# Cross-attention and expert layer: PSUM banks split four and two, buffers of turned weights in sets

**Profiler page.** How to read it: one execution, slowest core, us unless ns; L and a number is a source line. 1 busy time by engine, 2 the same in 40 slices (tenths; PEclk the granted TensorE clock), 3 DMA queues, 4 the chain that set the end, 5 groups by cost and what they waited for, 6 DMA issues and landing times.

```text
span 754.2 us, 14932 instructions
## 1 busy us (share of the span) xinstructions
PE 710.1 (94%) x5258; PEld 567.6 (75%) x5258; DVE 606.5 (80%) x1443; ACT 484.7 (64%) x821; POOL 236.6 (31%) x233
## 2 busy tenths in 40 slices
PE   7799999999999999998699998999999999999994
PEld 4455565666566656655488777999999999999994
DVE  6797897899789887974678857988888888888752
ACT  1587887878787898883213105666666666676652
POOL 7437605361354600004111011233333333333313
PEclk9899999999999999999899999999999999999998
DMA  8584535432451321002500017677777777776622
GB/s 264 142 256 113 141 125 133 102 113 48 144 154 47 93 58 28 30 1 85 196 0 29 29 42 262 218 201 211 214 200 200 208 209 200 210 206 196 168 43 29
DMA packets 78365, 100.82 MB, mean 134 GB/s; under 512 B 5728, under 2 KB 55264, under 8 KB 78304
## 3 DMA queue, kind: packets, MB, share of 16 engines
q1 hardware_dynamic: 72160, 91.65, 40.4%
q0 software_dynamic: 6144, 8.39, 6.4%
HBM read 82.20 MB, written 17.83 MB: 133 GB/s over the span
## 4 chain that ended last, share of the span: by engine, by line
PE 74%; DVE 9%; issue 4%; ACT 4%; DMA 4%; SPq 2%; POOL 1%; DVEq 0%; ACTq 0%
PE ps_t L1230 11%; PE ps_t L1309 7%; PE ps_u L1241 7%; PE ps_t L1310 7%; PE ps_t L1311 7%; PE ps_s L1212 5%; PE ps_s L1427 4%; PE ps_s L1429 4%; PE ps_s L1428 4%; PE ps_u L1309 2%; PE ps_u L1310 2%; PE ps_u L1311 2%; DMA ctx_sb<-in_ctxT 2%; PE ps_m L1263 2%; ACT sp L751 2%
## 5 line engine op out<-in xcount | busy, mean ns | idle before, releaser
L751 ACT ACTIVATE sp<-sp,mn 128x512 f32<-128x512 f32 x256 | 181.9, 725 | 36.8 <-DVE mn L907 35.7
L907 DVE CUSTOM_DVE_ANT_0 sp<-ps_s,am 128x512 f32<-128x512 f32 x256 | 172.2, 684 | 33.6 <-PE ps_s L1212 32.9
L1230 PEld LDWEIGHTS ps_t<-ident,sp 128*128 128x128 f32 x1024 | 121.6, 142 | 76.8 <-issue 41.2
L1230 PE MATMUL ps_t<-ident,sp 128*128 128x128 f32 x1024 | 157.0, 278 | 5.7 <-DVE pt L915 2.4
L1309 PE MATMUL ps_t<-x_hi,w_hi 128*128 128x256 f32 x384 | 110.6, 288 | 2.6 <-DVE x_lo L1148 2.6
L1310 PE MATMUL ps_t<-x_lo,w_hi 128*128 128x256 f32 x384 | 108.0, 281 | 0.0
L1311 PE MATMUL ps_t<-x_hi,w_lo 128*128 128x256 f32 x384 | 107.8, 281 | 0.0
L758 ACT ACTIVATE pt<-ps_t 128x512 f32<-128x512 f32 x160 | 95.0, 594 | 19.1 <-PE ps_u L1241 14.5
L722 POOL DMA_INDIRECT xg<-xn_rows,idx x32 | 38.0, 1187 | 209.6 <-DVE wt L1143 204.8
L1212 PE MATMUL ps_s<-ks,qs 96*128 96x512 bf16 x256 | 98.2, 386 | 4.1 <-DMA ks<-k_parts 4.0
L873 ACT ACTIVATE gl<-ps_t 128x256 f32<-128x256 f32 x96 | 36.8, 384 | 70.7 <-PE ps_t L1311 69.9
(11 more groups left out here) (229 smaller groups left out, 1459.9 us busy)
## 6 DMA issues: line engine op xcount, KB each, us to landing
raw<-in_WgT SPq DMA_DIRECT2D x32, 512.0 KB, 4.1
raw<-in_WuT SPq DMA_DIRECT2D x32, 512.0 KB, 3.7
wd<-in_WdT SPq DMA_DIRECT2D x32, 512.0 KB, 4.3
q_stacks<-parts SPq DMA_DIRECT2D x48, 128.0 KB
qs<-q_stacks SPq DMA_DIRECT2D x15, 384.0 KB, 4.5
mk<-in_mask SPq DMA_DIRECT2D x14, 256.0 KB, 6.2
k_parts<-parts SPq DMA_DIRECT2D x24, 128.0 KB
am<-in_adj SPq DMA_DIRECT2D x3, 1024.0 KB, 7.3
```

Of the source, the lines that this page charges most:

```text
L751: act.activation(sp[u % SP_RING][:, :], sp[u % SP_RING][:, :], ACT.Exp, bias=mn[:, u % SP_RING:u % SP_RING + 1], scale=-1.0).then_inc(s_ex ...
L907: dve.tensor_tensor_reduce(sp[u % SP_RING][:, :], ps_s[u % 3][:, :], am[b % 2][:, qt, :], 1.0, LARGEST, ALU.add, ALU.min, mn[:, u % SP_RIN ...
L1230: i = pe.transpose(ps_t[s % 3][:, P * qt:P * qt + P], sp[(4 * h + qt) % SP_RING][:, P * kt:P * kt + P], ident[:, :])
```

**Starting point.**

| what | value |
| --- | --- |
| time, median of 3 runs | 756.35 us (755.67 to 758.89) |
| the profiled execution's own time | 756.17 us |
| its span | 754.2 us |
| mean granted clock of TensorE, share of full speed | 0.986 |
| attention, first to last score | 21.3 to 335.2 us |
| TensorE busy, 100 to 200 us | 99.10 us |
| VectorE busy, 100 to 200 us | 88.08 us |
| ScalarE busy, 100 to 200 us | 83.60 us |

**Task.**

```python
x = x + xattn(layernorm(x), ctx, ctx, adj, mask, ...)   # B=4, S=512, E=256, H=16 heads, D=16
x = x + ffn(layernorm(x), ...)                          # 16 experts, top-k tokens each, and a shared MLP

scores = einsum('bhqd,bhkd->bhqk', Q, K) / sqrt(D) + adj
scores = where(mask == 0, -inf, scores)
weights = softmax(scores, axis=-1)
out = einsum('bhqk,bhkd->bhqd', weights, V)
```

**Change tried.** The banks `ps_s` become four and `ps_t` two, with the waits moved to match. The ring of 22 buffers `pt` becomes 20 buffers in five sets of four. A head takes a whole set, and the sets are given back by column of keys: the product of a group and a column frees the four buffers that it read, one from each head, and these form the next free set. The bank that `ps_t[2]` was for early jobs and for the expert stage is now `ps_s[3]`.

```diff
@@ -38,7 +38,7 @@
 BATCH_STEPS = 64
 QK_RING = 3
 SP_RING = 13
-PT_RING = 22
+PT_SETS = 5
 LAG = 7
 PV_AT, PV_EVERY = 5, 4
 BY_VECTOR = (1, 3, 6, 8, 12, 14)
@@ -159,8 +159,8 @@
         k_d = nc.dram_tensor("k_parts", [B, H, 3, DH, S], BF16, kind="Internal").ap()
         xn2_d = nc.dram_tensor("xn2_rows", [T, D], F32, kind="Internal").ap()
 
-        ps_s = [ctx.enter_context(nc.psum_tensor(f"ps_s{i}", [P, 512], F32)) for i in range(3)]
-        ps_t = [ctx.enter_context(nc.psum_tensor(f"ps_t{i}", [P, 512], F32)) for i in range(3)]
+        ps_s = [ctx.enter_context(nc.psum_tensor(f"ps_s{i}", [P, 512], F32)) for i in range(4)]
+        ps_t = [ctx.enter_context(nc.psum_tensor(f"ps_t{i}", [P, 512], F32)) for i in range(2)]
         ps_u = ctx.enter_context(nc.psum_tensor("ps_u", [P, 512], F32))
         ps_m = ctx.enter_context(nc.psum_tensor("ps_m", [P, 512], F32))
 
@@ -207,7 +207,7 @@
         va = [sb(f"va{i}", [P, QT, H, 32], F32, att) for i in range(2)]
         sp = [sb(f"sp{i}", [P, S], F32, att) for i in range(SP_RING)]
         mn = sb("mn", [P, SP_RING], F32, att)
-        pt = [sb(f"pt{i}", [P, S], F32, att) for i in range(PT_RING)]
+        pt = [sb(f"pt{i}", [P, S], F32, att) for i in range(4 * PT_SETS)]
 
         att.close()
 
@@ -322,7 +322,7 @@
 
 
         ps_i, ps_c, ps_d, ps_x = ps_s[0], ps_s[1], ps_s[2], ps_m
-        ps_g = [ps_t[0], ps_t[1], ps_t[2], ps_u]
+        ps_g = [ps_t[0], ps_t[1], ps_s[3], ps_u]
         ps_dn = [ps_d, ps_c]
 
         def out_half(e, ch):
@@ -411,9 +411,15 @@
         for s in range(LAG, UNITS + LAG):
             act_before.append(act_before[-1] + by_act(s))
 
-        def products_of(n):
-
-            return 4 * (n // 16) + n % 4 + 1
+        pt_place, pt_free_at = {}, {}
+        free_sets = [(list(range(4 * i, 4 * i + 4)), 0) for i in range(PT_SETS)]
+        for G in range(4 * B):
+            for h in range(4):
+                places, products = free_sets.pop(0)
+                for kt in range(4):
+                    pt_place[16 * G + 4 * h + kt], pt_free_at[16 * G + 4 * h + kt] = places[kt], products
+            for kt in range(4):
+                free_sets.append(([pt_place[16 * G + 4 * h + kt] for h in range(4)], 4 * G + kt + 1))
 
         def wait_moved(eng, s):
 
@@ -444,7 +450,7 @@
                      for t in (sp[SP_RING - 4], sp[SP_RING - 3])]
 
         def bank(j):
-            return (ps_m, ps_s[0], ps_s[1], ps_t[0], ps_t[1], ps_t[2], ps_u)[j.bank]
+            return (ps_m, ps_s[0], ps_s[1], ps_t[0], ps_t[1], ps_s[3], ps_u)[j.bank]
 
         block = ctx.enter_context(nc.Block())
 
@@ -753,9 +759,9 @@
             def move_pt(s):
                 act.wait_ge(s_tr, s - LAG + 1)
                 n = s - LAG
-                if n >= PT_RING:
-                    act.wait_ge(s_pv, products_of(n - PT_RING))
-                act.activation(pt[n % PT_RING][:, :], ps_t[s % 3][:, :], ACT.Copy).then_inc(s_eva, 1)
+                if pt_free_at[n]:
+                    act.wait_ge(s_pv, pt_free_at[n])
+                act.activation(pt[pt_place[n]][:, :], ps_t[s % 2][:, :], ACT.Copy).then_inc(s_eva, 1)
 
             def empty(j):
                 act.wait_ge(s_m, j.n + 1)
@@ -904,15 +910,15 @@
                     dve.wait_ge(*((s_am0, u - 1) if 2 <= u < QT else (s_am, QT * b + qt + 1 - 2 * (b > 0))))
                 if u >= SP_RING:
                     dve.wait_ge(s_tr, 4 * ((u - SP_RING) // 4 + 1))
-                dve.tensor_tensor_reduce(sp[u % SP_RING][:, :], ps_s[u % 3][:, :], am[b % 2][:, qt, :], 1.0, LARGEST,
+                dve.tensor_tensor_reduce(sp[u % SP_RING][:, :], ps_s[u % 4][:, :], am[b % 2][:, qt, :], 1.0, LARGEST,
                                          ALU.add, ALU.min, mn[:, u % SP_RING:u % SP_RING + 1]).then_inc(s_added, 1)
 
             def move_pt(s):
                 dve.wait_ge(s_tr, s - LAG + 1)
                 n = s - LAG
-                if n >= PT_RING:
-                    dve.wait_ge(s_pv, products_of(n - PT_RING))
-                dve.tensor_copy(pt[n % PT_RING][:, :], ps_t[s % 3][:, :]).then_inc(s_evd, 1)
+                if pt_free_at[n]:
+                    dve.wait_ge(s_pv, pt_free_at[n])
+                dve.tensor_copy(pt[pt_place[n]][:, :], ps_t[s % 2][:, :]).then_inc(s_evd, 1)
 
             def statistics(n, b, t):
                 if n:
@@ -1207,9 +1213,9 @@
                     wait_job(pe, "sq", 0, h)
                 if u == 4 * BY_TENSOR or (G and u % 16 == 0):
                     pe.wait_ge(s_qkin[G % QK_RING], 16 * 4 * (G // QK_RING + 1))
-                if u >= 3:
-                    pe.wait_ge(s_added, u - 2)
-                pe.matmul(ps_s[u % 3][:, :], qs[G % QK_RING][:, h, P * qt:P * qt + P], ks[G % QK_RING][:, h, :],
+                if u >= 4:
+                    pe.wait_ge(s_added, u - 3)
+                pe.matmul(ps_s[u % 4][:, :], qs[G % QK_RING][:, h, P * qt:P * qt + P], ks[G % QK_RING][:, h, :],
                           start=True, stop=True).then_inc(s_score, 1)
 
             scored = [0]
@@ -1224,10 +1230,10 @@
                 h, kt = (s - LAG) // 4, (s - LAG) % 4
                 if kt == 0:
                     pe.wait_ge(s_exp, 4 * h + 4)
-                if s - 3 >= LAG:
-                    wait_moved(pe, s - 3)
+                if s - 2 >= LAG:
+                    wait_moved(pe, s - 2)
                 for qt in range(QT):
-                    i = pe.transpose(ps_t[s % 3][:, P * qt:P * qt + P], sp[(4 * h + qt) % SP_RING][:, P * kt:P * kt + P], ident[:, :])
+                    i = pe.transpose(ps_t[s % 2][:, P * qt:P * qt + P], sp[(4 * h + qt) % SP_RING][:, P * kt:P * kt + P], ident[:, :])
                 i.then_inc(s_tr, 1)
 
             def pv(G, kt):
@@ -1238,7 +1244,7 @@
                 wait_moved(pe, 4 * (4 * G + 3) + LAG + kt)
                 b, g = G // 4, G % 4
                 for j in range(4):
-                    i = pe.matmul(ps_u[32 * j:32 * j + 32, :], va[b % 2][:, kt, 4 * g + j, :], pt[(16 * G + 4 * j + kt) % PT_RING][:, :],
+                    i = pe.matmul(ps_u[32 * j:32 * j + 32, :], va[b % 2][:, kt, 4 * g + j, :], pt[pt_place[16 * G + 4 * j + kt]][:, :],
                                   start=(kt == 0), stop=(kt == 3))
                 i.then_inc(s_pv, 1)
```

**Outcome.** The edit cost 2.4% of the run time.

| what | before | after |
| --- | --- | --- |
| time, median (range) | 756.03 us (755.67 to 758.89, 4 runs) | 775.32 us (774.52 to 776.53, 4 runs) |
| ratio after to before | | 1.024, 95% interval 1.0208 to 1.0272 |
| span of the profiled execution | 754.2 us | 774.6 us |
| first to last score | 21.3 to 335.2 us | 21.8 to 354.8 us |
| from the last score to the end | 419.0 us | 419.8 us |

The kernel is 19 us slower, and nearly all of it lies in the attention: 333.0 us from first to last score in place of 313.9. What follows the attention takes as long as before, within 0.8 us.

The account below looks back on a forecast made before the run. The prediction held that TensorE, ScalarE and VectorE run at close rates in the attention and their waits for one another set the steps. Its terms summed as 756 - 9 - 4 + 9 = 752 us, 738 to 770 eight times in ten.

Parts of the forecast that it names:

- The sets remove ScalarE's wait for products, 9 us: In the attention, sets freed about six steps early end ScalarE's 14.5 us of waits for products, gaining some 9 us.
- The fourth score bank gives 4 us: In the attention, TensorE waited 11.8 us for VectorE to empty a score bank; a fourth bank saves 4 us.
- Two banks of turned weights cost 9 us: In the attention, block s waits for copy s-2, costing 0.05 to 0.1 us over about half the steps, some 9 us.
- The other side: 0.08 us a step more over all 256 steps, 772 us: In the attention, VectorE's job-delayed scores lengthen the two-bank loop; kernel ends near 772 us; slower by over 0.5%: chance 0.35.

**Why the kernel became slower, and where the prediction failed.**

The main cause is the third bank of turned weights, taken away. With that alone done to the kernel before, it takes 786.2 us in place of 755.7, 30.5 us more. The two other parts don't make up for it: the sets of four buffers give 10.9 us back when there are two banks (5.2 us when there are three), and the fourth score bank gives nothing (775.33 us without it, 775.32 us with it).

The prediction was 752 us, with a range of 738 to 770 and 0.46 on faster by over 0.5% against 0.35 on slower. The kernel took 775.3 us, slower and outside the range. Its steps:

**The sets remove ScalarE's wait for products, 9 us.** The mechanism was right, the size too large. The wait was 14.5 us before and no such wait is left in the copies' row after. With the sets alone the kernel took 750.4 us in place of 755.7, so the gain was 5.2 us, about a third of the wait. TensorE was busy for 99.1 of the 100 us from 100 to 200 us in the kernel before, so it had other work during most of these waits, as far as the modelled ends of matmuls tell.

**The fourth score bank gives 4 us.** It gave 0: 775.33 us without it, 775.32 us with it. The 11.8 us behind this term were misread. They are waits of the weight loads, in the stretch of 60 to 340 us, and after the change they were 12.6 us, with the fourth bank and without it. The matmuls of the scores had 4.1 us of idle time in the kernel before, and 4.0 of them were for keys from memory. So TensorE lost nothing there to a missing bank, and the page of before already showed it. A further reason can be that TensorE issues scores at fixed places of its program order, one or two ahead at most, and the change didn't move them; no run took out the fourth bank with the scores moved.

**Two banks of turned weights cost 9 us.** This is the step that decided it, and it failed by its size: 24.9 us with the sets (775.3 against 750.4) and 30.5 us without. The loop was the right one, from a score through mask, exponential and copy to the turning two blocks on. But it was priced with mean durations laid end to end, 1.16 us a step, and set against steps of 1.1 us that were themselves an average. Three things were left out: VectorE's copies, waits in line, and the steps with jobs, which were taken to fit.

VectorE makes 6 copies of 16, each behind the mask of the next step, and these ended more of TensorE's idle time than ScalarE's did: in the kernel after, the matmuls of the turning stood idle for 10.4 us until a copy of VectorE had ended and for 8.0 us until one of ScalarE had, in place of 2.4 and 2.2 us. In one place a score, its mask, VectorE's copy and the turning behind it took 1.87 us within one step, without a job, and TensorE stood idle for 0.83 us.

The steps with jobs didn't fit. Between the same markers in both kernels (the turning of the gate's rows, once a batch), 64 steps with the projections of queries and keys went from 80.9 to 85.4 us, 0.07 us a step, and 64 steps without them from 74.7 to 81.0 us, 0.10 us a step, and in both the gain of the sets is already taken off. The first 113 steps lost 6.7 us. So the steps with more jobs lost too, if less. There a job ahead of a mask on VectorE can lengthen the loop. In one place a mask started 3.12 us after its scores had been issued, behind work on a normalization, and TensorE stood idle for 1.04 us until the copy behind that mask and its exponential had ended, where it had run on before. How the 24.9 us divide among these three was not measured.

**The other side: 0.08 us a step more over all 256 steps, 772 us.** The prediction named this as the strongest way to slower: VectorE late with a score because of jobs, every step of the attention a little longer. The direction is what happened, and the time came within 3.3 us. That it came so close is in part luck, since the 772 us were built on 13 us of gains of which 5 came, and VectorE's copies weren't in it. The side on which a bank was scarce could be read before: the matmuls of the turning stood idle for copies for 4.6 us with three banks already, those of the scores for masks not at all, and the change took a bank from the first. The 22.6 us that TensorE's loads waited for ScalarE's copies said the same but overstated it, since the matmuls ran on through most of that time.

The sum with the measured terms is 756 - 5 - 0 + 25 = 776 us. It must come out, as the 25 us are the time of the kernel after less that with the sets alone.

How the loss arises was tested in two ways. With ScalarE copying before it takes the exponential, the kernel took 770.7 us, only 4.6 us less: the copy then waits for the turning, 37.8 us in place of 3.1, and holds the exponential up. So the copy's place behind the exponential is a small part at most. With the score of each step issued one step earlier, so that mask, exponential and the copies of both engines come earlier, it took 757.7 us, 17.7 us less, and the idle time of the turning's matmuls for copies fell from 18.4 to 8.2 us. The same edit with three banks for turned weights (and three for scores) gave 5.0 us. So 12.7 of the 24.9 us go with the late scores, in kernels that differ in the score banks too; how much the fourth score bank gave, once scores came earlier, was not separated. What makes up the other 12.2 us was not shown.

The Trainium skill, page Perfetto Trace Analysis, section Optimizing Tensor Performance, says to rotate independent matmul groups through PSUM banks so that one bank is emptied while the next is filled. The traces agree and add the size here: with a rotation of two in place of three the idle time of the turning's matmuls until a copy ended went from 4.6 to 18.4 us.

**What to carry to other kernels.**

A bank of a ring is worth what its reuse loop lacks, so before one is moved, look at which ring's consumer ends the idle time of TensorE's matmuls. Here 4.6 us stood against the turned weights' ring and nothing against the scores', and the bank went the wrong way. Don't read this from the rows of the weight loads alone: they showed 22.6 and 11.8 us, most of it while matmuls ran. Price a loop that crosses three engines, each in its own program order, by every engine that closes it (ScalarE's copies and VectorE's), with its queues and its short steps, not with mean durations laid end to end. Here a loop that came out within a few per cent of the mean step cost 24.9 us. A further score bank gave nothing with the scores issued where they were, and issuing them one step earlier gave 5.0 us with three and three banks, at no bank's cost (745.5 us in place of 750.4).

**What the runs showed of the hardware that was not expected.**

The weight loads can show long waits that cost nothing. In the kernel before 14.7 us of waits for masks stand before the loads of the scores, and their matmuls had no idle time for a mask.

ScalarE took a copy and an exponential at nearly the same speed in every kernel (584 and 721 ns after, 594 and 725 before, and 584 to 594 and 717 to 725 over all of them), and the granted clock of TensorE stayed at 1.00, the 2.4 GHz level, from 100 to 300 us in both, though its loads were busy for 58.87 and 56.50 us of each 100 in place of 62.95 and 62.55. The loss is waiting; no engine slowed down.
